# Value additions of a graph kernel spread over two chunks of a round, each place loaded at its addition

### What is the reference?

```python
def _nnconv(x, src, dst, edge_attr, ew, eb, rw, rb):
    W = (edge_attr @ ew + eb).reshape(edge_attr.shape[0], x.shape[1], rw.shape[1])
    xj = x[src]
    msg = jnp.einsum('ei,eio->eo', xj, W)
    agg = jax.ops.segment_sum(msg, dst, num_segments=x.shape[0])
    return agg + x @ rw + rb
...
h = jnp.maximum(_layernorm(x, axis=-1), 0.0)
for i in range(N_LAYERS - 1):          # N_LAYERS = 3
    h = _nnconv(h, src, dst, edge_attr, edge_w[i], edge_b[i], root_w[i], root_b[i])
    h = _batchnorm(h, bn_gamma[i], bn_beta[i])
    h = jax.nn.relu(h)
h = jax.nn.relu(_nnconv(h, src, dst, edge_attr, edge_w[-1], edge_b[-1], root_w[-1], root_b[-1]))
return x + (h @ pred_w + pred_b)
```

### What does the change do?

The additions to x_all are spread: the one of slot 0 stays in the first chunk of the next round, those of slots 1 and 2 go to its second chunk, behind the g_sum addition of the first. The semaphore is raised by the last. The register load of a place now stands right ahead of its own addition; after a layer's last round, all three places are loaded ahead and all three additions stay together.

```diff
@@ -1013,16 +1013,17 @@
                     at = g_sum[:, bass.ds(base, CW)]
                     v.tensor_tensor(at, at, ps_g[:, j, G_FEAT], ALU.add).then_inc(s_add, 1)
 
-                def x_add_step(r, first):
-
-                    bases = [base_of(r * SLOTS + i) for i in range(SLOTS)]
-                    dve.wait_ge(s_agg, (r + 1) * SLOTS + done)
-                    if not first:
-                        dve.wait_ge(s_xadd, r + 1 + layer * ROUNDS)
-                    for i in range(SLOTS):
-                        at = x_all[i * GW:i * GW + D, bass.ds(bases[i], CW)]
+                def x_add_step(r, slots, bases):
+
+                    for i in slots:
+                        base = bases[i] if bases else base_of(r * SLOTS + i)
+                        if i == slots[0]:
+                            dve.wait_ge(s_agg, (r + 1) * SLOTS + done)
+                            dve.wait_ge(s_xadd, r + 1 + layer * ROUNDS)
+                        at = x_all[i * GW:i * GW + D, bass.ds(base, CW)]
                         last = v.tensor_tensor(at, at, ps_g[i * GW:i * GW + D, SLOTS - 1, G_X], ALU.add)
-                    last.then_inc(s_xadd, 1)
+                    if i == SLOTS - 1:
+                        last.then_inc(s_xadd, 1)
 
                 def step(r, j, first, last):
                     then = ahead(r, j, last, 1)
@@ -1040,9 +1041,11 @@
                             dve.wait_ge(s_cleared, layer * TURNS)
                     if j:
                         add_step(r, j - 1, first)
+                        if j == 1 and not first:
+                            x_add_step(r - 1, range(1, SLOTS), None)
                     elif not first:
                         add_step(r - 1, SLOTS - 1, False)
-                        x_add_step(r - 1, False)
+                        x_add_step(r - 1, range(1), None)
                     if later := ahead(r, j, last, 2):
                         hot_b_step(*later, first and j + 2 < SLOTS, layer)
                     if then:
@@ -1056,8 +1059,9 @@
                 rounds(dve, step)
                 dve.wait_ge(s_bases, 1)
                 more = further_count(DVE)
+                bases = [base_of((ROUNDS - 1) * SLOTS + i) for i in range(SLOTS)]
                 add_step(ROUNDS - 1, SLOTS - 1, False)
-                x_add_step(ROUNDS - 1, False)
+                x_add_step(ROUNDS - 1, range(SLOTS), bases)
                 dve.wait_ge(s_add, done + CHUNKS)
                 dve.wait_ge(s_xadd, 1 + (layer + 1) * ROUNDS)
 
```

### What did one profiled run look like?

One profiled execution on the slowest core, in us unless ns is written; L12 is line 12 of the kernel. 1 busy time (PEld: TensorE's weight loads), 2 busy tenths in 40 slices (PEclk: granted clock), 3 DMA queues, 4 the chain that ended last, 5 costly groups with the idle time before them and its releaser, 6 DMA issues.

```text
span 7091.4 us, 181713 instructions
## 1 busy us (share of the span) xinstructions
PE 6983.4 (98%) x53960; PEld 6425.2 (91%) x53960; DVE 6722.1 (95%) x10317; ACT 5403.2 (76%) x15726; POOL 5272.4 (74%) x5527
## 2 busy tenths in 40 slices
PE   7999999999999999999999999999999999999999
PEld 6999999999999899999999999989999999999998
DVE  8999999999999899999999999989999999999998
ACT  7777777777777677777777777767777777777776
POOL 5777777777777677777777777767777777777775
PEclk9999999999999999999999999999999999999999
DMA  2221111111121122222221112111112221112111
GB/s 66 32 32 32 32 32 32 32 33 32 32 32 32 31 32 32 32 32 32 33 32 32 32 32 32 32 30 32 32 32 32 32 33 32 32 32 32 32 32 31
DMA packets 620032, 232.56 MB, mean 33 GB/s; under 512 B 431106, under 2 KB 619055, under 8 KB 619732
## 3 DMA queue, kind: packets, MB, share of 16 engines
q1 hardware_dynamic: 444596, 186.77, 10.2%
q0 software_dynamic: 175392, 45.25, 9.7%
HBM read 225.53 MB, written 5.94 MB: 33 GB/s over the span
## 4 chain that ended last, share of the span: by engine, by line
PE 81%; DVE 12%; issue 4%; DVEq 2%; DMA 0%; ACT 0%; POOL 0%; POOLq 0%; ACTq 0%
PE ps_p L545 68%; PE ps_g L574 9%; DVE picked L956 4%; PE ps_g L592 2%; DVE zxs L979 2%; DVE zxs L983 2%; DVE hots_b L897 2%; DVEq L1004 1%; PE ps_g L590 1%; DVE masks L950 0%; DVE place_hot L1000 0%; DVE x_all L1024 0%; PE ps_p L665 0%; PE ps_p L667 0%; PE ps_p L597 0%
## 5 line engine op out<-in xcount | busy, mean ns | idle before, releaser
L449 POOL DMA_INDIRECT zxs<-h_table,src_s x5481 | 5216.4, 952 | 1730.3 <-issue 1680.7
L545 PE MATMUL ps_p<-h_split,hots_a 125*128 125x400 f32 x18792 | 3621.1, 348 | 13.3 <-ACT hots_a L713 12.5
L545 PEld LDWEIGHTS ps_p<-h_split,hots_a 125*128 125x128 f32 x18792 | 3380.9, 188 | 15.2 <-issue 6.9
L545 PE MATMUL ps_p<-h_split,hots_b 125*128 125x400 f32 x12528 | 2491.8, 351 | 0.0
L545 PEld LDWEIGHTS ps_p<-h_split,hots_b 125*128 125x128 f32 x12528 | 2230.9, 188 | 175.9 <-issue 175.0
L713 ACT ACTIVATE hots_a<-fars 125x1536 fp32r<-125x1536 f32 x783 | 1165.0, 1488 | 1567.7 <-PE ps_p L545 1567.6
L721 ACT ACTIVATE onehot<-iota,fact_s 128x32 f32<-128x32 f32 x9396 | 2069.6, 309 | 3.7 <-DMA fact_s<-x_all 3.7
L956 DVE TENSOR_TENSOR picked<-ps_p,masks 128x1200 f32<-128x1200 f32 (+1 forms) x1566 | 1870.2, 1194 | 44.0 <-issue 10.2
L704 ACT ACTIVATE fars<-code_s,rowpart_neg 125x384 f32<-125x384 f16 x3132 | 1663.0, 604 | 17.1 <-DMA code_s<-code_table 16.8
L983 DVE TENSOR_TENSOR zxs<-ps_g,zxs 128x1536 f32<-128x1536 f32 x783 | 1376.4, 1758 | 104.5 <-DMA zxs<-h_table,src_s 7.6
L970 DVE TENSOR_REDUCE zxs<-picked 128x48 f32<-128x1200 f32 x783 | 1098.8, 1403 | 80.8
(11 more groups left out here) (117 smaller groups left out, 913.0 us busy)
## 6 DMA issues: line engine op xcount, KB each, us to landing
code_s<-code_table SPq DMA_DIRECT2D x783, 156.2 KB
zxs<-h_table,src_s POOLq DMA_INDIRECT x5481
attr_s<-in_edge_attr SPq DMA_DIRECT2D x783, 48.0 KB
src_s<-in_src SPq DMA_DIRECT2D x783, 6.0 KB
fact_s<-facts_table SPq DMA_DIRECT2D x780, 9.0 KB
facts_table<-x_all SPq DMA_DIRECT2D x1, 2349.0 KB, 7.6
g_sum<-in_dst SPq DMA_DIRECT2D x1, 1566.0 KB, 6.8
h_table<-zxs SPq DMA_DIRECT2D x12, 125.0 KB
```

The source lines that it names most:

```text
L449: pool.indirect_dma_start(out=to, out_offset=None, in_=h_table, in_offset=bass.IndirectOffsetOnAxis(ap=rows[:, t:t + 1], axis=0)).then_inc ...
L545: last = mm(ps_p[:, bank, 0:PART * D], hot[:, m, k * P:(k + 1) * P], h_split[:, h, m, :], start=(m == 0 and h == 0), stop=(m == PARTS - 1 ...
```

### What were the times without the change?

| what | value |
|---|---|
| median of 3 runs | 7084.6 us (7083.65 to 7095.41) |
| the profiled execution | 7093.21 us, span 7091.4 us |
| TensorE matmul | 6983.4 us busy, 98% of the span |
| VectorE | 6722.1 us busy, 95% |
| ScalarE | 5403.2 us busy, 76% |
| GpSimd | 5272.4 us busy, 74% |
| TensorE idle ahead of the grouped sums (L574) | 41.0 us, of it 30.5 us released by the products (L983) |
| addition to x_all (L1024), 783 of them | 220.1 us busy, 281 ns each |
| addition to g_sum (L1014), 783 of them | 219.7 us busy, 281 ns each |

### What did the forecast say?

The prediction took TensorE to bound the kernel, with VectorE close behind. A 2.0 us stall less 1.0 us of catching up, taken as 0.9 us over 261 rounds, made 235 us: 7320 us, range 7230 to 7440 us.

### Faster or slower?

Run time went up by 5.3%.

| | before | changed |
|---|---|---|
| median | 7084.12 us | 7463.54 us |
| ratio | 1 | 1.0531 (95% interval 1.0513 to 1.055) |
| span of the profiled execution | 7091.4 us | 7460.5 us |

The change makes the kernel 379 us slower, 379 / 261 = 1.45 us in each round.

The account below looks back on a forecast made before the run.

Parts of the forecast that it names:

- the hold: ScalarE's copy of the third chunk's attributes waits for the last addition to x_all and is held 5.7 us.
- the first stall: TensorE wants g_copy at 3016.10, but it would end near 3018.1: a stall of 2.0 us at first.
- what is not paid each round: VectorE, 1.0 us behind TensorE, catches up, so the signal comes 1.0 us earlier; about 1.0 us a round is left.
- the round it was added to: The old round's idle 0.26 us of TensorE may be absorbed or not; 0.9 us a round was taken.
- what bounds the kernel: TensorE, busy 98% of the span, bounds the kernel, with VectorE at 95% close behind.
- The way to the other side: ScalarE has slack for the late signal: TensorE's 35 us of waits go, 7050 us; chance of over 0.2% faster 0.06.

### Why the prediction had the cause and the side right, and the size too small

The prediction was 7320 us (7230 to 7440). Measured were 7463.54 us against 7084.12 us: 379 us slower, where 235 us was forecast.

**Main cause.** ScalarE's copy of the third chunk's attributes waits for the last addition to x_all. The change moves that addition from the first chunk of a round, where it was done before the copy was due, behind the products of the second. ScalarE's stream is in order, so hots_a (the one-hots of the next picks) and g_copy (the copied sums that TensorE places) are late behind it, and TensorE's placement waits for g_copy: 366.7 us over the run against 7.5 before. Through TensorE's picks and VectorE's products this closes into a loop of 27.91 us, against a round of 26.46 us on average before; 261 x 1.45 = 379 us. With only this hold removed, by moving the copy behind g_copy, the changed kernel took 7300.49 us and that wait was back to 7.5 us. With the signal 1.2 us later the wait grew by 1.19 us. With the additions spread and the places loaded together the time was 7463.98 us, the same as with the change. By the Trainium skill, PSUM — Partial Sum Buffer, "Engine vs sequencer instructions", the queues of ScalarE, VectorE and GpSimd are strictly first in, first out. The trace agrees: the one-hots' distances, which need nothing of the additions, start 0.19 us after the held copy.

**Right: the hold and the first stall.** The prediction said that the copy would be held until the additions of the second chunk were done, that only a wait of 1.75 us ahead of hots_a could absorb it, and that TensorE would at first stall 2.0 us. In the changed kernel the copy starts 2.88 us after the second chunk's products do, g_copy 4.52 us after the copy, and the placement 0.40 us after g_copy. Put onto the timeline of before, where these products started at 3010.30 us, that gives 3010.30 + 2.88 + 4.52 + 0.40 = 3018.10 for the placement that stood at 3016.10: 2.0 us.

**Mis-sized: what is not paid each round.** The prediction took 1.0 us off, for VectorE catching up with TensorE. Before, VectorE's multiplication started 3008.16 - 3007.18 = 0.98 us after TensorE's placement that follows the pick it reads. It waits for that pick's end, and in the changed kernel it starts 3024.37 - 3024.17 = 0.20 us after that placement. It caught up 0.78 us, and the step should have read 1.2 us. That is 0.22 us a round, 57 us in all.

**Failed: the round it was added to.** The prediction added its stall to the one round that it had read, which lasted 26.71 us and held 0.26 us of idle time of TensorE, and took another 0.1 us off for that idle time. The loop is 1.20 us longer than that round, as the corrected step says. But the average round before was 26.46 us, 0.25 us shorter than the one read: 65 us. The 0.1 us taken off made 26 us. 235 + 57 + 65 + 26 = 383 us, within 4 us of the measured loss. This sum was made after the result; the loop's parts were read from the changed kernel.

**Half right: what bounds the kernel.** The prediction named TensorE and put VectorE close behind. It passed over GpSimd, which the page before shows busy 74%. GpSimd's gathers follow each other with 0.30 us of issue between them, and the two together are (5216.4 + 1680.7) / 261 = 26.4 us of each round before, as long as the round. It did not cause this loss: in the changed kernel its stream takes (5411.2 + 1647.4) / 261 = 27.0 us of a round of 27.9 us, and GpSimd itself waits 204.7 us for TensorE. But it is the next limit. With the hold removed the time was 7300 us and not 7084, as about one gather in every round is slow once the additions are spread (267 of 5481 took over 1.1 us, against 11 before). With the hold removed and one gather in seven left out it was 7089.13 us.

**The way to the other side.** The prediction named 7050 us for the case that the hold finds slack and only the cheaper additions count: it put that gain at some 35 us, though it had given 31 us as the most that TensorE's waits for products could give back. With the loads at the additions and all three additions in the first chunk, the kernel took 7059.71 us against 7094.49, a gain of 35 us of which those waits are 20 us. So the size of the gain agrees, in part by luck. With the additions spread it did not show: not with the hold removed and one gather in seven left out (7089.13 us against 7092.52), and not in the change (7463.54 us, and 7463.98 us with the places loaded together).

### What carries over to other kernels?

Before an operation is moved later on one engine, look up every wait on its semaphore and ask what stands behind each wait in that engine's stream: a small copy that waits early holds up everything behind it. Here it could be placed later at no cost of its own (7463.54 to 7300.49 us, and no change when the same move was made on the kernel before). Size such a stall as a closed loop, add its parts from start to start, and compare it with the average round of the whole run, not with the one at hand (26.46 us and 26.71 us here). An engine that shows 74% busy with a constant gap between its instructions may be full; busy plus issue time per round tells (26.4 us of 26.46 us for GpSimd here).

### What did the runs show that was not expected?

- A gather issued by GpSimd takes 0.94 us. At some moments, with VectorE's four hots_b operations (f16 in, 0.26 us apart) beside it, it is held and takes over 1.1 us, mostly 1.4 to 2.2 us. About one gather a round was held so in each kernel with the spread additions. In the kernel before, and in that with only the copy moved, 10 or 11 of 5481 took over 1.1 us, though 1347 other gathers of the kernel before overlapped hots_b too. The Trainium skill, SBUF — State Buffer, "Who interferes with whom", says that VectorE's two-port modes and GpSimd lock each other out of a shared port pair for a whole instruction, and that GpSimd then can't write the descriptors of its transfers. The trace agrees in kind: the gathers over 1.1 us that overlapped hots_b end at one of two distances after the last of the hots_b operations, 0.125 us (196 of 255 in the changed kernel) or 1.02 us (243 of 259 in the changed kernel with the copy moved), as if held near their end or near their start. No run names VectorE's mode, and what sets the phase, and so whether the two meet, was not tried.
- A wait of 1.41 us a round left TensorE's granted clock at full speed (the pick behind it took 4.61 us). With the signal 1.2 us later the wait was 2.60 us. The granted clock behind it was 0.63 on average, first at 1.2 GHz (0.50) and then at 2.4 GHz (1.00) again, and the pick took 6.16 us: another 1.55 us a round.
- A register load right ahead of each addition beat loading three places first: 0.9945 (0.9929 to 0.9962) with all additions in the first chunk, and no difference in the spread form (7463.54 and 7463.98 us).
